# A new table of planned begins for a fused cross-attention and expert kernel

**Trace summary.** The page is one execution under the profiler, slowest core; times in us unless marked ns, Lnnn a source line. Parts: engine busy times, 40 slices in busy tenths (PEclk is TensorE's granted clock), DMA queues, the critical chain, the costliest instruction groups (busy, mean ns, idle before and its releaser), DMA issues.

```text
span 383.8 us, 7033 instructions; the slowest of 8 cores (378.0 to 383.8 us)
## 1 busy us (share of the span) xinstructions
PE 371.3 (97%) x2228; PEld 295.9 (77%) x2228; DVE 288.7 (75%) x732; ACT 193.8 (51%) x482; POOL 180.8 (47%) x230
## 2 busy tenths in 40 slices
PE   5898999999999999999999999999999899999996
PEld 3896777767778787768888787888777788888884
DVE  1759699889878989988886775658779765675566
ACT  2643566699678886874845463212233232242220
POOL 3113237363533758673645664844245345355241
PEclk9699999999999999999999999999999999999999
DMA  7953550000399568632321233322233233353202
GB/s 212 292 198 119 132 203 2 1 3 3 99 288 216 161 188 185 139 95 63 84 77 61 85 110 111 83 57 57 79 82 88 83 105 104 117 163 109 85 0 109
DMA packets 23812, 42.69 MB, mean 111 GB/s; under 512 B 2784, under 2 KB 4832, under 8 KB 23776
## 3 DMA queue, kind: packets, MB, share of 16 engines
q1 hardware_dynamic: 22912, 40.68, 37.5%
q10 hardware_dynamic: 864, 1.57, 1.1%
HBM read 34.90 MB, written 6.82 MB: 109 GB/s over the span
## 4 chain that ended last, share of the span: by engine, by line
PE 87%; DVE 6%; issue 2%; DMA 2%; ACT 1%; DVEq 0%; SPq 0%; ACTq 0%
PE bank L1179 22%; PE bank L1204 20%; PE bank L1102 11%; PE bank L1056 6%; PE bank L1046 6%; PE bank L1122 5%; PE bank L1141 5%; PE bank L999 3%; PE bank L1069 3%; PE bank L1088 3%; DMA k_raw<-L_xattn_Wk_dram 2%; DVE x L975 1%; PE bank L1159 1%; PE bank L1151 1%; DVE kq L854 1%
## 5 line engine op out<-in xcount | busy, mean ns | idle before, releaser
L975 DVE SCALAR_TENSOR_TENSOR x<-bank,gates,x 128x512 f32<-128x512 f32 x128 | 90.4, 745 | 22.8 <-PE bank L1204 22.4
L691 POOL TENSOR_SCALAR probs<-probs,row_inv 128x384 f32<-128x384 f32 (+1 forms) x128 | 71.2, 573 | 60.9 <-DVE row_inv L888 60.9
L760 ACT ACTIVATE probs<-neg_scores,neg_max 128x384 f32<-128x384 f32 (+1 forms) x128 | 75.0, 591 | 14.4 <-DVE neg_max L879 10.6
L709 POOL TENSOR_TENSOR values_lo<-raw_expert,values_hi 128x512 fp32r<-128x512 f32 x32 | 41.4, 1294 | 62.1 <-ACT values_hi L798 62.1
L879 DVE CUSTOM_DVE_ANT_0 neg_scores<-bank,window 128x384 f32<-128x384 f32 (+1 forms) x128 | 62.8, 517 | 6.1 <-PE bank L1088 3.1
L806 ACT ACTIVATE active_hi<-bank 128x512 fp32r<-128x512 f32 x32 | 19.1, 598 | 73.7 <-PE bank L1179 70.0
L709 POOL TENSOR_TENSOR keys_lo<-raw_expert,keys_hi 128x512 fp32r<-128x512 f32 x32 | 41.5, 1298 | 28.6 <-ACT keys_hi L798 28.6
L1102 PE MATMUL bank<-ident,probs 128*128 128x128 f32 x352 | 53.4, 276 | 0.0
L1179 PE MATMUL bank<-x_t_hi,keys_hi 128*128 128x512 f32 x128 | 51.3, 401 | 0.9 <-DVE active_lo L963 0.9
L1204 PE MATMUL bank<-values_hi,active_hi 128*128 128x512 f32 x128 | 51.0, 398 | 0.1
L1102 PEld LDWEIGHTS bank<-ident,probs 128*128 128x128 f32 x352 | 41.7, 140 | 11.8 <-issue 2.5
(11 more groups left out here) (124 smaller groups left out, 667.1 us busy)
## 6 DMA issues: line engine op xcount, KB each, us to landing
raw_expert<-L_ffn_keys_dram SPq DMA_DIRECT2D x32, 256.0 KB, 2.7
raw_expert<-L_ffn_values_dram SPq DMA_DIRECT2D x32, 256.0 KB, 2.6
stack_k<-k_scratch SPq DMA_DIRECT2D x12, 320.0 KB, 7.5
stack_q<-q_scratch SPq DMA_DIRECT2D x12, 256.0 KB, 5.0
c_raw<-ctx_dram SPq DMA_DIRECT2D x8, 256.0 KB, 8.6
x_in<-x_dram SPq DMA_DIRECT2D x4, 512.0 KB, 8.5
k_scratch<-k_stage SPq DMA_DIRECT2D x4, 512.0 KB, 4.8
q_scratch<-q_stage SPq DMA_DIRECT2D x4, 512.0 KB, 4.2
```

The costliest lines, as they stand in the source:

```text
L691: pool.tensor_scalar(p, p, row_inv[:, u % RING:u % RING + 1], 1.0, ALU.mult, ALU.mult).then_inc(normed, 1)
L709: pool.tensor_tensor(split_w[what][1][:, n % 2, :], raw_expert[number % NRAW][:], split_w[what][0][:, n % 2, :].bitcast(F32), ALU.subtract ...
L760: act.activation(probs[:, u % RING, lo:hi], neg_scores[:, u % NSM, lo:hi], ACT.Exp, bias=neg_max[:, u % RING:u % RING + 1], scale=-1.0, ac ...
L975: dve.scalar_tensor_tensor(out=x2[blk][:, t, :], in0=bank[value_ring(n * TB + t)][:], scalar=gates[:, blk, t, e:e + 1], in1=x2[blk][:, t, ...
```

**Starting point.**

- median of 3 runs: 382.75 us (381.95 to 385.75)
- the profiled execution: 385.63 us, span of its slowest core 383.8 us
- spans of the eight cores: 378.0 to 383.8 us
- TensorE busy: 371.3 us, 97% of the span
- VectorE busy: 288.7 us, 75%
- ScalarE busy: 193.8 us, 51%
- GpSimd busy: 180.8 us, 47%
- share of TensorE in the chain that ended last: 87%

**Reference program.**

```python
# per core: x, ctx (1024, 512); 16 heads of 32; 16 experts of 128
q, k, v = layernorm(x) @ Wq + bq, ctx @ Wk + bk, ctx @ Wv + bv
scores = q k^T / sqrt(32), only where |key - query| <= 128
x = x + softmax(scores) v @ Wo + bo
h = layernorm(x)
p = sigmoid(h @ expert_sel^T); the 4 largest per token, divided by their sum, times route_scale -> gates
x = x + sum over the experts e of gates[e] * (relu(h @ keys[e]) @ values[e])
```

**Change tried.** Only the table of planned begins is new; the code that reads it stays. The planner that wrote it now counts the time of changes between strip modes of the tensor array and the port that VectorE and GpSimd share. Steps of one kind keep their order among themselves; how the kinds are interleaved on an engine changes. Also the bank that a projection uses and the slot of a stage follow from the order.

```diff
 TIMES = {
...
-        "round": (1776, 1832, 1889, 1946, 2193, 2249, 2297, 2515, 2571, 2619, 2927, 3346, 3432, 3701, 6219, 7202,
...
+        "round": (1775, 1832, 1890, 1947, 2152, 2209, 2257, 2517, 2574, 2622, 2984, 3353, 3437, 3835, 6281, 7279,
...
-        "score": (3690, 3938, 4338, 4862, 5191, 5538, 6299, 6612, 6971, 7339, 7774, 8223, 8765, 9268, 9676, 10097,
-        10596, 10614, 10632, 10924, 11007, 11025, 11134, 11218, 11327, 11345, 11428, 11537, 11555, 12083, 12095,
...
+        "score": (3600, 3951, 4451, 4925, 5264, 5686, 6332, 6670, 7036, 7414, 7834, 8339, 8892, 9406, 9823, 10275,
+        10767, 10785, 10803, 11163, 11181, 11358, 11376, 11394, 11571, 11589, 11766, 11784, 11801, 12244, 12256,
...
-        20772, 20784, 21268, 21349),
...
+        20618, 21042, 21189, 21610),
...
-        35015, 35560, 36107),
-        "value": (16247, 16384, 16518, 16586, 17020, 17088, 17213, 17419, 17659, 17728, 17846, 17915, 18206, 18274,
...
+        35330, 35809, 36424),
+        "value": (16270, 16647, 16716, 17094, 17277, 17345, 17723, 17897, 17965, 18137, 18205, 18342, 18547, 18616,
...
-        35907, 36168, 36234, 36300, 36366, 36431, 36497, 36563, 36629),
-        "final": (29003, 31715, 32538, 32585, 36510, 36575, 36641, 36707),
...
+        36067, 36292, 36485, 36551, 36617, 36683, 36749, 36814, 36880),
+        "final": (28783, 29347, 32786, 34153, 36761, 36827, 36892, 36958),
...
 }
```

More of the change, by code:

```diff
@@ L68 @@
 TIMES = {
-        "job": (52, 849, 993, 1137, 1281, 1425, 1569, 1713, 1749, 1785, 1821, 1857, 1949, 2041, 2132, 2176, 2219,
[4 rows of a table removed]
-        "c_hi": (298, 370, 952, 1024, 1116, 1188, 1260, 1332),
-        "c_lo": (361, 433, 1015, 1087, 1179, 1251, 1323, 1395),
-        "round": (1776, 1832, 1889, 1946, 2193, 2249, 2297, 2515, 2571, 2619, 2927, 3346, 3432, 3701, 6219, 7202,
-        7481, 7711, 7955, 8190, 8716, 9523, 11564, 12472),
-        "evac": (1848, 1914, 1980, 2294, 2450, 2516, 2576, 2636, 2702, 2761, 2999, 3492, 3557, 3900, 4257, 4580, 5265,
@@ L79 @@
[L79 to L86, removed]
@@ L87 @@
-        "ln_rstd": (1601, 1702, 2204, 2306, 5233, 5454, 5620, 6467),
-        "ln_apply": (1691, 2046, 2360, 2405, 5823, 6024, 7146, 7835),
-        "sel_split": (4019,),
-        "score": (3690, 3938, 4338, 4862, 5191, 5538, 6299, 6612, 6971, 7339, 7774, 8223, 8765, 9268, 9676, 10097,
[5 rows of a table removed]
-        "mask": (3762, 3796, 3831, 3865, 4067, 4114, 4162, 4210, 4485, 4533, 4641, 4689, 4950, 4997, 5052, 5100, 5326,
[7 rows of a table removed]
-        "exp": (3807, 3857, 3907, 3958, 4126, 4187, 4248, 4309, 4544, 4605, 4706, 4767, 5023, 5084, 5145, 5206, 5377,
[7 rows of a table removed]
@@ L112 @@
-        "invert": (3966, 4012, 4352, 4770, 5045, 5148, 5156, 5464, 6357, 6365, 6372, 6748, 6885, 7035, 7257, 7433,
[4 rows of a table removed]
-        "norm": (3985, 4030, 4076, 4121, 4371, 4427, 4790, 4846, 5065, 5121, 5177, 5286, 5342, 5398, 5508, 5564, 6377,
[7 rows of a table removed]
-        "turn": (4102, 4307, 4410, 4615, 4636, 4933, 5058, 5247, 5463, 5496, 5701, 5734, 6041, 6074, 6371, 6404, 6559,
[7 rows of a table removed]
-        "move": (4318, 4359, 4451, 4737, 4778, 4986, 5267, 5304, 5516, 5573, 5869, 5787, 6171, 6218, 6424, 6461, 6608,
[8 rows of a table removed]
-        "load_stack": (9164, 10354, 12670, 14441),
[3 rows of a table removed]
@@ L146 @@
-        "o_hi": (7310, 8328, 9704, 11989, 14650, 17153, 20015, 22549),
-        "o_lo": (7373, 8678, 10169, 12165, 14794, 18926, 21843, 22612),
-        "load_res": (11891, 21383),
-        "raw": (10945, 11938, 12952, 12999, 13940, 15298, 15806, 16062, 16188, 16956, 17550, 17675, 17801, 17995,
[4 rows of a table removed]
-        "split": (12679, 12950, 14167, 15864, 15915, 16454, 17351, 17439, 17513, 17796, 18487, 18539, 18749, 19559,
[4 rows of a table removed]
-        "split_lo": (13807, 15165, 15673, 15929, 16055, 16823, 17417, 17542, 17668, 17862, 18553, 18679, 19041, 19625,
[4 rows of a table removed]
@@ L164 @@
-        "out": (12653, 12762, 12853, 13045, 13137, 13228, 13442, 13533, 13703, 14038, 14141, 14232, 22934, 23026,
-        23117, 23550, 23710, 23801, 24029, 24120, 24211, 25030, 25849, 25940),
-        "hidden": (15264, 15419, 15487, 15617, 15992, 16060, 16161, 16316, 16655, 16758, 16827, 16907, 17282, 17350,
[8 rows of a table removed]
-        "act_hi": (15731, 16404, 17002, 17686, 18438, 19158, 19784, 20629, 21589, 22321, 23012, 24055, 24988, 25875,
-        26443, 26966, 27776, 28271, 28902, 29477, 30093, 30572, 31170, 31666, 32213, 32829, 33376, 33906, 34402,
@@ L177 @@
-        34949, 35496, 36044),
-        "act_lo": (15872, 16545, 17181, 17888, 18501, 19222, 19848, 20913, 21653, 22384, 23076, 24119, 25070, 25939,
-        26507, 27029, 27858, 28335, 29083, 29541, 30156, 30706, 31253, 31730, 32277, 32892, 33440, 33989, 34466,
-        35015, 35560, 36107),
-        "value": (16247, 16384, 16518, 16586, 17020, 17088, 17213, 17419, 17659, 17728, 17846, 17915, 18206, 18274,
[8 rows of a table removed]
-        "add": (16403, 16479, 16870, 16936, 17115, 17318, 17384, 17586, 17754, 17822, 18091, 18157, 18301, 18369,
[8 rows of a table removed]
@@ L199 @@
-        "final": (29003, 31715, 32538, 32585, 36510, 36575, 36641, 36707),
-        "res_bias": (12601, 12727, 13403, 14126, 22087, 22913, 23040, 23166),
-        "out_evac": (12971, 13346, 13844, 14350, 23234, 23918, 24805, 26058),
[6 rows of a table removed]
[L208 to L213, removed]
+        "job": (52, 849, 993, 1137, 1281, 1425, 1569, 1713, 1749, 1785, 1821, 1857, 1949, 2040, 2135, 2178, 2222,
[4 rows of a table added]
@@ new lines @@
+        "c_hi": (298, 370, 952, 1024, 1116, 1188, 1260, 1332),
+        "c_lo": (364, 436, 1018, 1090, 1182, 1254, 1326, 1447),
+        "round": (1775, 1832, 1890, 1947, 2152, 2209, 2257, 2517, 2574, 2622, 2984, 3353, 3437, 3835, 6281, 7279,
+        7588, 7813, 8057, 8312, 8847, 9623, 11729, 12619),
+        "evac": (1862, 1973, 2039, 2206, 2508, 2574, 2634, 2693, 2759, 2819, 3056, 3425, 3510, 3908, 4412, 4771, 4956,
+        5739, 6307, 6368, 7360, 7658, 7876, 8120, 8374, 8929, 9797, 10331, 10720, 11116, 11901, 12722),
@@ new lines @@
+        "store": (1940, 2051, 2117, 2284, 2586, 2771, 3134, 3755, 9007, 9875, 11979, 12800),
+        "load_weight": (9922, 9969),
+        "weight": (560, 700, 790, 880, 2004, 2669, 3163, 3258, 11122, 11255),
+        "weight_lo": (626, 766, 856, 946, 2112, 2923, 3271, 3576, 11740, 11967),
+        "load_rest": (3228,),
+        "load_tokens": (3708, 3849),
+        "ln_stats": (1513, 1614, 1715, 2105, 4311, 5218, 5638, 5799),
+        "ln_rstd": (1626, 1727, 1829, 2347, 5190, 5575, 5751, 5913),
@@ new lines @@
+        "ln_apply": (1817, 1928, 2272, 2462, 6250, 6625, 6735, 7278),
+        "sel_split": (2879,),
+        "score": (3600, 3951, 4451, 4925, 5264, 5686, 6332, 6670, 7036, 7414, 7834, 8339, 8892, 9406, 9823, 10275,
[5 rows of a table added]
+        "mask": (3690, 3724, 3759, 3793, 4045, 4092, 4140, 4188, 4545, 4600, 4689, 4839, 5019, 5067, 5122, 5170, 5340,
[7 rows of a table added]
+        "exp": (3735, 3785, 3894, 3944, 4103, 4164, 4225, 4286, 4603, 4664, 4754, 4979, 5099, 5160, 5221, 5282, 5706,
[7 rows of a table added]
+        "invert": (3839, 4269, 4592, 4648, 4831, 5114, 5443, 5901, 5908, 5916, 6209, 6243, 6924, 7146, 7154, 7651,
[4 rows of a table added]
@@ new lines @@
+        "norm": (3858, 3904, 4289, 4334, 4612, 4668, 4724, 4780, 4850, 4906, 5134, 5243, 5463, 5519, 5966, 6022, 6078,
[7 rows of a table added]
+        "turn": (4035, 4057, 4535, 4557, 4856, 4889, 5009, 5042, 5330, 5457, 5490, 5617, 5649, 5770, 6263, 6296, 6416,
[7 rows of a table added]
+        "move": (4236, 4277, 4656, 4737, 4909, 4941, 5062, 5343, 5383, 5510, 5557, 5669, 6115, 6162, 6339, 6376, 6701,
[8 rows of a table added]
+        "load_stack": (9297, 10487, 12988, 14736),
[3 rows of a table added]
+        "o_hi": (7366, 8449, 9853, 12100, 14962, 16201, 20649, 22813),
+        "o_lo": (7428, 9255, 10439, 12353, 15051, 16925, 21167, 22963),
@@ new lines @@
+        "load_res": (12093, 21644),
+        "raw": (11116, 12847, 12894, 12941, 15018, 15917, 16066, 16713, 17117, 17243, 17553, 17791, 18239, 18420,
[4 rows of a table added]
+        "split": (13347, 13398, 15292, 16248, 16919, 17031, 17189, 17451, 18041, 18153, 18437, 18988, 19627, 19678,
[4 rows of a table added]
+        "split_lo": (13753, 15784, 15910, 16580, 16984, 17110, 17420, 17658, 18106, 18287, 18979, 19104, 19692, 19939,
[4 rows of a table added]
+        "out": (12819, 12911, 13072, 13267, 13358, 13449, 13785, 13900, 13991, 14298, 14390, 14481, 23076, 23236,
@@ new lines @@
+        23327, 23829, 23920, 24011, 24513, 24741, 24900, 25380, 25927, 26292),
+        "hidden": (15584, 15727, 15853, 15921, 16202, 16339, 16407, 16579, 16889, 16957, 17025, 17208, 17504, 17573,
[8 rows of a table added]
```

(17 more changed lines are left out.)

**Estimate beforehand.** TensorE was taken to bound the kernel, busy 40.00 of 40 us. A distance shorter by 1.8 us plus 0.9 from an earlier first score made 2.7, from 382.75 to 380.0; only part expected: 380.8 us, range 376.5 to 385.5.

**Effect.** The edit saved 1.0% of the run time.

| | before | after |
|---|---|---|
| median of 4 runs | 382.35 us (381.95 to 385.75) | 378.75 us (378.17 to 380.44) |
| profiled execution, span of its slowest core | 385.63, 383.8 us | 378.25, 376.4 us |
| TensorE busy | 371.3 us | 368.0 us |
| VectorE busy, 732 instructions in both | 288.7 us | 281.3 us |
| ScalarE, GpSimd busy | 193.8, 180.8 us | 193.1, 180.8 us |

The ratio is 0.9898, with a 95% interval from 0.9853 to 0.9943: 1.0% faster. Some executions of these kernels show several cores at a granted clock of about 0.92 or less throughout and take 397 us or more; they, and such cores of a profile, are left out of every time and median here.

A forecast was written before the change was run, and what follows sets the result against it.

The forecast's parts named there:

- its full sum: Whole kernel: 1.8 us shorter distance plus 0.9 from the earlier first score, 2.7 us from 382.75, or 380.0.
- the changes of kind: TensorE's switches between kinds of work, such as transposes and products: about 0.08 us each, well over a hundred of them.
- the 5.2 us lost against the old table: First score to last addition: the old table planned 329.4 us, the trace has 334.6; some 65 switches at 0.08.
- TensorE bounds the kernel, so only a denser stream or hidden delays can help: TensorE busy 40.00 of 40 us in the stretches shown, VectorE 34.46 and 34.52; gains only from TensorE's stream or delays inside.
- A change of kind costs 0.08 us, and 65 of them are the 5.2 us lost against the plan: First value projection product after turning probabilities takes 0.31 us, the next 0.22; some 65 such costs would make 5.2 us.
- The visit that the prediction read: TensorE's return from turning probabilities to the value projection: first product 0.31 us (62.20 to 62.51), the next 0.22.
- If the new plan is kept, the distance from the first score to the last addition falls by 1.8 us: First score to last addition: 334.6 us in the trace, 332.8 in the new table, so 1.8 us less if kept.
- The first score gives 0.9 us more, and the start can hardly be commanded by the table: First score planned at 36.00 instead of 36.90; the first 40 us wait on loads and splits outside the table.
- The new order may slip as the old one did: Rival: same 5.2 us slip, through late VectorE; 3.4 us more less 0.9 gives 385.3; slower by over 1%: chance 0.14.

**Why the time came out inside the range, and by another mechanism than forecast.**

The change took 382.35 us to 378.75, ratio 0.9898 (0.9853 to 0.9943). The prediction was 380.8 us, with 2.7 us as its full sum; 3.6 were measured. Direction and range held, two steps of the reasoning did not. That the number came out near was in part luck: the stops that made the gain stand nowhere in the sum, and the changes of kind, to which it gave the 5.2 us lost against the old table, cost next to nothing.

The main cause: before the change, some VectorE instructions stood still while GpSimd ran a subtraction of its own, and TensorE waited for what they were to deliver. The new order sets the two apart. Two layer norm applications took 3.13 us instead of 1.1, a weight subtraction 2.58 instead of 1.22, a copy of 16 columns 1.25 instead of 0.17. VectorE was busy 288.7 us before and 281.3 after with the same 732 instructions. It was shown by leaving every order as it was and only holding GpSimd back or cutting its work at these places: 378.20 us, ratio 0.9876 (0.9799 to 0.9952). The yardstick, the time from the first product of K's second half (the keys of the last 512 tokens) to the last addition, fell from 355.4 to 351.2 us, against 351.1 with the whole new table. The other way round, the new order with the two collisions of the start put back lost 1.7 us of the yardstick, of 2.9 expected. The Trainium skill, SBUF — State Buffer, section "SBUF: two separate sides", says that VectorE and GpSimd share one pair of ports as an exclusive lock: whichever starts first keeps it for its whole instruction and the other waits, where VectorE is in a two-port mode or has two inputs in SBUF. The trace agrees: GpSimd's subtraction began at 287.39 us and the copy at 287.46, and they ended at 288.68 and 288.71.

"TensorE bounds the kernel, so only a denser stream or hidden delays can help": right. It went from its first projection product to its last product in 366.06 us before and 361.11 after on the same core, 4.4 of the 4.95 us being four stops behind VectorE. The waits of TensorE were in the profile before the prediction (1.3, 0.6, 0.9 and 0.3 us), but the sum didn't use them. Nor has it a term for the shared port, though the change was described as a planner that now counts it: it was put at nothing without a reason, and it was the gain.

"A change of kind costs 0.08 us, and 65 of them are the 5.2 us lost against the plan": this step failed. The product behind transposes is 0.08 us longer, but the run of transposes in front is shorter by as much. In the kernel before, where no work on strips of 32 stands beside them, three transposes and that excess take 0.24 + 0.09 us, six take 0.57 + 0.08, so 0.11 for each transpose in both and nothing for the change. (The visit that the prediction read, from 61.89 us, stood behind such work; its three transposes took 0.31.) Core 3 before, starts in the first column:

```profile
66.64 0.82 PE L1102 MATMUL bank<-ident,probs 128*128 128x128 f32 x6
67.21 0.47 PE L1056 MATMUL bank<-wv_hi,c_t_lo 128*128 128x512 f32 x1
67.52 0.39 PE L1056 MATMUL bank<-wv_hi,c_t_hi 128*128 128x512 f32 x1
...
132.35 0.49 PE L1102 MATMUL bank<-ident,probs 128*128 128x128 f32 x3
132.59 0.48 PE L1046 MATMUL bank<-x_t_lo,wq_hi 128*128 128x512 f32 x1
132.91 0.39 PE L1046 MATMUL bank<-x_t_hi,wq_lo 128*128 128x512 f32 x1
```

Work on strips of 32 rows or columns of the tensor array does cost: the product in front of it takes 0.32 us (61.01 to 61.33 on core 3 before) and the one behind 0.34 (40.40 to 40.74 on core 1), against 0.23. The Trainium skill, TensorEngine Tiling (Array Packing), section "Key Properties", says that a change of tiling mode drains TensorE, and the longer products on both sides agree. But the runs of such work went from 30 to 31, so nothing was saved there. The new order through the attention alone, with 35 changes of kind fewer, moved the yardstick by 0.2 us where 0.08 us each would have made 2.8.

"If the new plan is kept, the distance from the first score to the last addition falls by 1.8 us": right in the main. The new table was kept much better, its 332.8 us coming out as 333.5 in the median of the cores, where the old table's 329.4 came out as 334.7. The fall is 1.2 us.

"The first score gives 0.9 us more, and the start can hardly be commanded by the table": this step failed too. Counted from the first product of K's second half, the first score starts at 17.3 us instead of 20.7. About 0.9 of these 3.4 us is work moved behind it, the rest is real: the new order of the start alone lowered the yardstick by 2.45 us, the new order of the end alone by 2.2. Two numbers of 1811 changed in the old table, one for GpSimd and one for VectorE, gave 2.2 on seven of the eight cores.

"The new order may slip as the old one did": it did not, but it has one new weak spot. It asks for the layer norm statistics of block 1 sooner, and VectorE waits 0.3 to 1.4 us for those tokens to arrive; on four cores TensorE then waits 0.2 to 0.6 us for the bank that VectorE was to empty next. That fits the difference between the two cores whose yardstick is 350.5 us and these four at 351.0 to 351.4. It isn't shown: no run isolated it, and a fifth core has 351.3 without that wait, its first score coming 0.6 us later than on the others.

**What to carry to other kernels.**

Before pricing a new order, list the bounding engine's own waits and follow each to its releaser: here four stops, 4.4 us together, were nearly all of what the new order won. Then look at the releaser's durations against the same form elsewhere: where one is several times too long and ends with an instruction of another engine, test for contention first: moving or delaying one step of the other engine may be enough. Ask then what the moved step itself waits for: on the one core where Wq came late, the subtraction that had been moved forward held up the layer norm, and TensorE waited 2.5 us. A cost read from one instruction behind a change counts only if the instructions in front of it don't give it back, so divide whole runs by their length.

**What the runs showed of the hardware.**

Some VectorE instructions with all operands in SBUF stood still beside GpSimd's subtractions (layer norm application 0.54 us alone, two in 3.13; subtraction of 1024 columns 1.22 against 2.58; copy of 16 columns 0.17 against 1.25). Not all of them did: in the router the replacements (MATCH_REPLACE8, 20 columns) took 0.16 to 0.17 us with GpSimd's subtraction running from 288.86 to 290.14, and as much apart from it, and the layer norm statistics (BATCH_NORM_STATS2, 512 columns) took 0.67 to 0.70 either way. With one operand in PSUM none was seen disturbed: the 128 additions took 730 to 753 ns and the remainders of k and q 0.73 to 0.76 us, beside GpSimd or not.

In the profile before, core 3 had a granted clock of 0.66 from 10 to 20 us (0.50, the lower level of 1.2 GHz, from 12 to 16). TensorE had stood idle there for 4.0 us before its first projection product, on the other cores for 0.8 to 2.3. Core 3 came to K's second half at 25.2 us; four cores with full clock came there at 19.2 to 20.0. How far the idle time caused it was not tried.
